# Rotary attention of a fused tower: opposite row groups for the two image halves

### Which function is being tuned?

```
q = x @ wq.T                                    # 16 heads of 64
k, v = split(x @ wkv.T)                         # one head
q = _rmsnorm(_rope(q), q_norm_w)
k = _rmsnorm(_rope(k), k_norm_w)
scores = einsum('bqgtd,bqgsd->bqgts', q, k) * scale
scores = where(mask, scores, NEG)
attn = softmax(scores, axis=-1)
out = einsum('bqgts,bqgsd->bqgtd', attn, v)
return out.transpose(0, 3, 1, 2, 4).reshape(Bx, Tx, C_heads) @ wo.T
```

### What was edited?

The row group (partitions 0 to 33 or 64 to 97) that holds a pair of heads is now opposite in the two image halves: head pair `two` stands at 64 * two for half 0 and at 64 * (1 - two) for half 1. The lengths' loop takes the image outside and the half inside, so consecutive products go to different column halves. The projection takes its weight block by the changed place. The numbers, shapes and operands of products stay the same.

```diff
+        def quad_rows(half, two):
+
+            at = 64 * (two ^ half)
+            return slice(at, at + HH)
+
...
         def pe_rot_lengths(pe, p, two):
-            at = bank(p, 0)[64 * two:64 * two + HH, N:N + 64].rearrange("p (k u r i) -> p k u r i", k=HALVES, u=2, r=2)
-            for half in range(HALVES):
-                for i in range(IMG):
+            for i in range(IMG):
+                for half in range(HALVES):
+                    at = bank(p, 0)[quad_rows(half, two), N:N + 64].rearrange("p (k u r i) -> p k u r i", k=HALVES, u=2, r=2)
                     last = nc.tensor.matmul(at[:, half, i // 8, :, i % 8],
                                             squares(p)[:, half, i, :, :].rearrange("p r t -> p (r t)"), pair_ones,
                                             start=True, stop=True)
...
         def pe_rot_scores(pe, p, half):
             for i in range(IMG):
                 for two in range(2):
-                    o = bank(p, i // 8)[64 * two:64 * two + HH, 0:N].rearrange("p (k i t) -> p k i t", k=HALVES, t=T)
+                    o = bank(p, i // 8)[quad_rows(half, two), 0:N].rearrange("p (k i t) -> p k i t", k=HALVES, t=T)
...
             for r in range(QUADS):
                 for half in range(HALVES):
-                    last = nc.tensor.matmul(bank(p, 0)[rows(half), 0:N], roto[:, QUADS * g + r, :], QQ[:, half, p, :, r, :],
+                    last = nc.tensor.matmul(bank(p, 0)[rows(half), 0:N], roto[:, QUADS * g + (r ^ 2 * half), :], QQ[:, half, p, :, r, :],
                                             start=r == 0, stop=r == QUADS - 1)
```

### What does the profiler show before the change?

How to read it: one execution, slowest core, us unless ns; L and a number is a source line. 1 busy time by engine, 2 the same in 40 slices (tenths; PEclk the granted TensorE clock), 3 DMA queues, 4 the chain that set the end, 5 groups by cost and what they waited for, 6 DMA issues and landing times.

```text
span 709.5 us, 21373 instructions
## 1 busy us (share of the span) xinstructions
PE 634.0 (89%) x9270; PEld 460.7 (65%) x9270; DVE 333.4 (47%) x711; ACT 397.8 (56%) x892; POOL 174.1 (25%) x238
## 2 busy tenths in 40 slices
PE   4999779889989979976889999979899999896897
PEld 4665457657757747744777776758767888664453
DVE  6558435236235335333477456585543466454100
ACT  3689546586586676574477676332433234342564
POOL 6000422122121121225411101365433255310000
PEclk9999879999999999996899999776779788878799
DMA  8997430000000000000000010000000000000000
GB/s 339 433 424 325 151 158 2 2 28 0 0 11 17 0 0 3 2 1 0 2 3 3 4 31 3 1 2 3 2 3 3 2 3 3 3 2 1 1 17 16
DMA packets 7184, 35.56 MB, mean 50 GB/s; under 512 B 3138, under 2 KB 3522, under 8 KB 4802
## 3 DMA queue, kind: packets, MB, share of 16 engines
q1 hardware_dynamic: 7106, 34.42, 12.2%
HBM read 33.86 MB, written 0.56 MB: 49 GB/s over the span
## 4 chain that ended last, share of the span: by engine, by line
PE 73%; DVE 10%; ACT 10%; issue 3%; POOL 2%; DMA 1%; DVEq 0%; SPq 0%; ACTq 0%; POOLq 0%
PE banks L737 6%; PE banks L416 6%; PE banks L498 6%; PE banks L491 6%; PE banks L262 4%; PE banks L402 4%; PE banks L328 4%; PE banks L295 3%; PE banks L543 3%; PE banks L533 3%; PE banks L266 3%; PE banks L507 3%; PE banks L1002 2%; PE banks L989 2%; PE banks L518 2%
## 5 line engine op out<-in xcount | busy, mean ns | idle before, releaser
L376 POOL TENSOR_TENSOR ES<-ES,stats 98x272 f32<-98x272 f32 x48 | 31.8, 663 | 152.6 <-DVE stats L372 152.6
L1472 POOL TENSOR_TENSOR arena<-arena,NR 128x544 f32<-128x544 f32 x32 | 40.2, 1257 | 74.5 <-DVE NR L1292 74.5
L498 PE MATMUL banks<-consts,ES 128*34 128x2 f32 x1024 | 47.7, 184 | 8.6 <-DVE arena L1292 8.5
L498 PEld LDWEIGHTS banks<-consts,ES 128*34 128x34 f32 x1024 | 46.5, 137 | 12.9 <-issue 12.5
L1077 ACT ACTIVATE arena<-arena 128x3072 f32<-128x3072 f32 x16 | 43.9, 2763 | 15.6 <-DMA arena<-in_img 10.9
L491 PE MATMUL banks<-Z,arena 64*128 64x272 f32 x256 | 50.6, 513 | 2.0 <-DVE NR L1292 1.8
L402 PEld LDWEIGHTS banks<-PH,VT 32*64 32x64 f32 x1536 | 40.4, 131 | 14.9 <-issue 12.6
L737 PE MATMUL banks<-arena,VT 128*64 128x256 f32 x384 | 46.6, 395 | 2.3 <-DVE VT L1221 2.3
L402 PE MATMUL banks<-PH,VT 32*64 32x68 f32 x1536 | 47.1, 224 | 0.0
L282 DVE TENSOR_TENSOR NR<-banks,NR 128x272 f32<-128x272 f32 x36 | 15.9, 442 | 66.0 <-ACT NR L278 65.7
L410 ACT COPY arena<-banks 128x272 f32<-128x272 f32 x96 | 32.7, 387 | 24.3 <-PE banks L402 24.2
(11 more groups left out here) (192 smaller groups left out, 1321.5 us busy)
## 6 DMA issues: line engine op xcount, KB each, us to landing
arena<-in_img SPq DMA_DIRECT2D x16, 1536.0 KB, 12.1
arena<-in_ff_r SPq DMA_DIRECT2D x1, 2064.0 KB, 11.9
LW<-in_layers SPq DMA_DIRECT2D x4, 483.5 KB, 3.3
arena<-in_rot_w SPq DMA_DIRECT2D x1, 1216.0 KB, 7.3
PH<-in_w_patch SPq DMA_DIRECT2D x1, 768.0 KB, 3.9
arena<-in_win_w SPq DMA_DIRECT2D x1, 704.0 KB, 3.8
out<-arena SPq DMA_DIRECT2D x8, 68.0 KB
arena<-in_top_w SPq DMA_DIRECT2D x1, 512.0 KB, 3.7
```

Of the source, the lines that this page charges most:

```text
L498: last = nc.tensor.matmul(at[:, half, i // 8, :, i % 8], squares(p)[:, half, i, :, :].rearrange("p r t -> p (r t)"), pair_ones, start=True ...
L1472: nc.gpsimd.tensor_tensor(q, q, NR[:, p].rearrange("p k (i t) -> p k i t", t=T), ALU.add).then_inc(r_done[p], 1)
```

### How long did it take before?

| | us |
|---|---|
| median of 3 runs | 710.38 |
| lowest and highest | 705.08, 711.84 |
| the profiled execution's own time | 712.46 |
| its span in the trace | 709.5 |
| PE (TensorE matmul) busy | 634.0 |
| PEld (TensorE weight load) busy | 460.7 |
| DVE (VectorE) busy | 333.4 |
| ACT (ScalarE) busy | 397.8 |
| POOL (GpSimd) busy | 174.1 |

### What was predicted before the run?

TensorE was taken to bound the rotary stage. Of 26.9 us less TensorE time in the lengths' products, about 24 us lie on the path; a quarter off for waits leaves 18 us gained: 692 us, range 681 to 704 us.

### Faster or slower?

The edit saved 3.3% of the run time.

| | before | after |
|---|---|---|
| median, us | 711.11 (4 runs) | 685.45 (4 runs) |
| lowest to highest, us | 705.08 to 716.95 | 684.75 to 687.05 |
| profiled execution, its span, us | 712.46, 709.5 | 684.9, 682.2 |
| mean granted TensorE clock | 0.904 | 0.927 |

The ratio is 0.967, with a 95% interval of 0.9605 to 0.9734: faster by 3.3%.

What follows compares the result with a forecast made beforehand.

Steps and rivals of the forecast that it cites:

- The price of a product: Lengths' products in the rotary stage: 20.3 ns per instruction like the scores, not 46.6, so 26.9 us less TensorE time.
- About 24 us of the 26.9 lie on the path: Line 498, the lengths' products: some 43 of its 47.7 us are on the chain, so about 24 us count.
- A quarter taken off for waits: Rotary stage: shorter bursts lengthen TensorE's waits for VectorE, already 8.5 us, leaving 18 us gained.
- the 2.9 us that I put off the path: Lengths' products: the part of the 26.9 us saving beyond the about 24 us said to lie on the chain.
- The granted clock: Rotary stage: denser work might lower it from 0.78 to 0.65, adding 27 us to 133 us; slower had chance 0.04.
- the way to a slower kernel at about 718 us: Rotary stage: a clock fall to 0.65 throughout outweighs the saving, with the waits included; slower had chance 0.04.

### Why was the prediction right, and which term was off?

The main cause of the gain is that the 512 products that sum the squares of the queries now change column half (the PSUM partitions 0 to 33 or 64 to 97 that they write) from one to the next, and that TensorE works on both halves side by side: a burst of 64 instructions fell from 2.22 to 1.16 us at the full clock, and all of them from 47.7 to 22.0 us. With the new loop order but one column half the burst stayed at 2.22 us and the kernel at 713.3 us. With the swapped rows but the old order it took 2.12 us and the kernel 714.5 us. With the PSUM bank changing in place of the column half it stayed at 2.22 us. Only both parts together bring the gain: 685.5 us with the half changing at each product, 687.4 us at every second, 689.2 us at every fourth.

**The price of a product: right, in part by luck.** I took it from the rotary scores, whose weights have the same shape and which already alternated: 20.3 ns per instruction, so 47.7 - 20.8 = 26.9 us less. It was 25.7 us. The Trainium skill, "TensorEngine Tiling (Array Packing)", Key Properties, says that different tiles can execute weight loads and matmuls in parallel; the halving of the burst from 2.22 to 1.16 us agrees. What I overlooked is that the two lines ran at different clocks. Summed over the half-clock stretches of the trace before, the scores spent 1.5 of their 20.8 us there, these products 26.4 of their 47.7. An estimate: with those shares unchanged, 1.16 / 2.22 of 47.7 us is 24.9, only 22.8 us less. The other 2.9 us came because after the change just 5.6 of the 22.0 us ran at half clock.

**"About 24 us of the 26.9 lie on the path": right as far as the runs show.** The stage from the first to the last of these products became 25.9 us shorter, and nothing else in the program moved by more than 0.7 us. When the products were issued twice in alternation, TensorE's time in them was 47.9 us again and the kernel took 714.7 us.

**A quarter taken off for waits: right in size.** I allowed 6 us. TensorE's idle time in the stage grew by 5.5 us, from 10.6 to 16.0, of which 3.9 us stand ahead of these bursts, where it waits for VectorE (8.5 to 12.4 us). The share of the chain of waits that VectorE holds rose from 10% to 14%. Together with the 2.9 us that I put off the path, though, 8.9 us were allowed for what measured 5.5.

**The granted clock: the term that was off.** I put the clock only on the losing side, as the way to a slower kernel at about 718 us (692 + 27 gives 719), and gave it no term in the sum, beyond what the scores' price held unseen. It rose, from 0.79 to 0.87 over the stage. The other matmuls there took 105.7 us in place of 111.3, 5.6 us less, which gives the waits' 5.5 us back; 27.0 of these 105.7 us ran at half clock, before it was 40.1 of 111.3. So the prediction of 692 us was 6.5 us too high, though 681 to 704 us held the 685.45. The 5.6 us come from one execution of each kernel. The direction is clear: the other matmuls took 118.7 us with the rows alone and 114.8 with every product twice, 104.5 and 106.4 with a change of half at every second and fourth product. The size is less so.

What the clock answers to is open. Doubling the products in the same time did not keep it up: it stood at 0.78. But in the kept traces a longer time in these products comes with fewer waits (TensorE is busy for 94% of the stage before and with doubling, 89% in the changed kernel), so the two are not told apart. And one fall before, at 531.7 us, comes 15 us after the last of these products.

### What carries over to other kernels?

Where many small products fill only one half of the weight columns (34 here), look at which PSUM partitions neighbouring ones write: if they stay in one column half, the other half idles, and a busy time per instruction of twice that of a like-shaped line points to it, if both ran at the same granted clock. Let the halves change at least every second product (two in a row cost 0.02 to 0.03 us of a 1.16 us burst here, four in a row lose a third of the gain in a burst, sixteen nearly all), and move the layout of what reads the results, if that is what stands in the way. When TensorE bounds a stage and its clock there is below full, count the clock on both sides of the sum, and compare prices at one clock.

### What did the runs show of the hardware?

Each column half keeps its own pace. At the full clock a half took 34.7 ns per instruction (a 34-column load with its two-column product) alone; beside the other, the two took 1.16 us for 64, 18.1 ns per instruction, and 2.23 us for 128, 17.4 ns. These figures include the end of a burst; within one, MATMUL instructions start 33 to 34 ns apart in one half and 16.7 ns apart on average in two. TensorE reached about three instructions ahead into the other half: 2.12 us with one change of half in a burst, 1.48 us with a change after every four products, 1.19 us after every two. The column half goes with the PSUM partitions written, and no run separates the weight columns from these partitions.

These products all contract over the full 128 rows. The Trainium skill, "TensorE: Matmul & The Clock Gate", Part 3, The mechanism, says under "What overlaps and what doesn't" that weight loads overlap with matmuls in flight only when the row group differs. By that sentence alone the change would have gained nothing. Here the row groups never differ, and 15 matmuls in a stretch of 0.4 us became 31; the measurement decides, and different column halves suffice.

The granted clock can fall while TensorE is busy. Four neighbouring windows of the kernel before (length, busy times, PEclk):

```profile
443.00:453.20 10.20, 10.06 (x113) 6.79 (x112) 7.67 (x14) 5.14 (x11) 5.16 (x5) 1.00 0.00 1
453.20:463.40 10.20, 10.20 (x86) 7.45 (x82) 3.40 (x6) 2.52 (x7) 2.51 (x2) 0.50 0.01 2
463.40:473.70 10.30, 9.07 (x222) 7.14 (x220) 9.77 (x12) 4.28 (x8) 7.20 (x6) 1.00 0.01 3
473.70:487.30 13.60, 9.87 (x132) 8.49 (x134) 7.80 (x13) 3.07 (x7) 6.27 (x6) 0.50 0.01 1
```

In the first TensorE is busy for 10.06 of 10.20 us at 2.4 GHz, and the second runs at 1.2 GHz. The Trainium skill, "TensorE: Matmul & The Clock Gate", HAM oscillation, tells of falls of the clock after idle stretches; the fall at 453.2 us has none before it. The next fall, at 473.7 us, does follow waits: TensorE was busy for 9.07 of 10.30 us. What decides between them no run here shows.
